# Scores of three cross-attentions as pairs of 64-row products in four PSUM banks

## The chip, the cores and the metric

The kernel runs on one core of a Trainium2 chip. The metric is the device time in microseconds (us) of one execution; the time before is the median of three runs. TensorE is called PE, its weight loads PEld, VectorE DVE, ScalarE ACT, GpSimd POOL.

## The reference

Four gated layers follow each other on x of 4 x 512 tokens by 128 features. Each has a cross-attention to a context of 77 keys and a feed-forward part. The change concerns the cross-attentions of layers 0, 1 and 2, each with 16 heads of 8 features:

```python
x = x + tanh(g_xattn[i]) * xattn_i(layernorm(x), ctx, ctx)
# xattn_i, heads split off q, k and v (layer 0: q, k, v are its inputs themselves)
attn = softmax(einsum('bhnd,bhsd->bhns', q, k) * scale)   # layer 0: a mask is added first
out  = einsum('bhns,bhsd->bhnd', attn, v)                 # heads joined again
out  = out @ W_out + b_out                                # layer 0: relu on top
```

Layers 1 and 2 make q, k and v by products with weights and a bias, layer 0 has none of these and its scale is 1. The feed-forward parts, among them the mixture of heads of layer 0, and layer 3 are not touched.

## The kernel before

`cross_attention` (from line 118) runs three times, as l0x (masked, with relu), l1x and l2x (with weights), and each run is a stage of its own with a barrier of all engines behind it (lines 100 to 106). The 2048 tokens are 16 tiles of 128. Keys and values are first spread out so that one product serves all heads: `k_bd` holds on row 8h + d the keys of head h, zero elsewhere, 16 x 77 = 1232 columns per batch; `v_bd` does the same for the values in ten chunks of 128 key rows (the last has 80), with a column of ones per head, which gives the softmax's sum.

The order of the work is written out by hand: each engine has its own `step(k, s)` that handles several tiles at once in fixed order, tile k, k - 1, k - 2 and the tile after next, and semaphores join the engines (a `after(engine, semaphore, count)` is a wait). PE's step (lines 214 to 262) does, in order: two score products of tile k into banks 0 and 1 of `ps_s`; turn xn of tile k + 1 (line 223, into `bank_a`); turn mixed of tile k - 2 (line 226, into `bank_b`); turn the ten chunks of the probabilities of tile k - 1 (line 232, into `ps_p`); the output product of tile k - 2 (line 242, in l0x a second one for the bias at line 244); the third score product of tile k; the query product of tile k + 1 (line 250, not in l0x); the weighted values of tile k - 1 (line 260, into `bank_b`, ten chunks). Every f32 product is two instructions on PE, a turn is one.

The heads are cut into three groups, each with one product on all 128 rows into a bank of its own:

```python
groups = [(0, 6), (6, 6), (12, 4)]                     # line 175
product = bank_a[:, 256:256 + D] if relu else ps_s[:, 2, PAD - D:]
nc.tensor.matmul(ps_s[:, j, 0:n * KEYS], q_t[:, s, :], k_bd[:, k // TPB, h:h + n, :],
                 start=True, stop=True).then_inc(scored, 1)      # line 211
```

So the output product's place is `bank_a` in l0x, from which ACT makes relu (line 307), and the end of the third score bank in l1x and l2x, from which DVE reads it directly when it adds to x (line 369).

ACT's step (lines 282 to 314): copy x turned (`x_t`, line 286), copy mixed turned (`m_t`, line 290), copy the turned probabilities in four pieces (`p_t`, lines 295 to 298), the query with its bias (line 302), relu in l0x (line 307), xn of tile k + 2 (line 310), the exponential over all 1232 columns (line 314). DVE's step (lines 335 to 387): per group the maximum (line 350) and the difference (line 356); in l0x it adds the mask (line 345) and POOL makes the difference (line 410); then it updates x of tile k - 2 and its statistics (lines 369 to 378), and divides the weighted values of tile k - 1 by their sums (`mixed`, lines 381 and 384). POOL also closes the normalisation's statistics (lines 418 and 420).

The mixture of heads, the stage behind l0x, already has products on 64 rows, two on the lower and two on the upper half, in the same order of code (lines 1374 to 1379):

```python
for half_at in range(0, SEQ, SEQ // 2):
    for r in range(2):
        rows = slice(r * MD, (r + 1) * MD)
        last = nc.tensor.matmul(score_bank(2 * p + r)[:, half_at:half_at + SEQ // 2],
                                q_t[rows, c, q * P:(q + 1) * P], k_t[rows, c, half_at:half_at + SEQ // 2],
                                start=True, stop=True)
```

Of the kernel before, what the change touches and what calls it, by code (L numbers as in the profile page):

```python
# [21 lines left out]
P = 128  # L22
D = 128
# [94 lines left out]
def cross_attention(nc, g, name, scale, gate, out_bias, weights=None, masked=False, relu=False, sync=None):  # L118
# [6 lines left out]
    wo = g.w[name + "_wo"]  # L125
    with stage(nc) as ctx:
# [29 lines left out]
        ps_s = ps("ps_s", [P, 3, PAD])  # L156
        ps_p = ps("ps_p", [P, 12, P])
        bank_a = ps("bank_a", [P, PAD])
# [16 lines left out]
        groups = [(0, 6), (6, 6), (12, 4)]  # L175
        delta_free = relued if relu else x_added

        product = bank_a[:, 256:256 + D] if relu else ps_s[:, 2, PAD - D:]
        scores_read = added_mask if masked else shifted
        v_turned = [ps_p[:, 0:CHUNKS, :], ps_s[:, :, :].rearrange("p a (c t) -> p (a c) t", t=P)[:, 0:CHUNKS, :]]  # L180
# [5 lines left out]
        def _(pe):  # L186
            if name in g.loaded:
                pe.wait_ge(g.loaded[name], g.count[name])
            if weights:
                for dst, n in ((bank_a, "wk"), (bank_b, "wv")):  # L190
                    nc.tensor.matmul(dst[:, 0:BATCH * KEYS], weights[n], g.ctx_t[:, :, :], start=True, stop=True).then_inc(kv_made, 1)
# [15 lines left out]
            def scores(k, s, j):  # L207
                h, n = groups[j]
                after(pe, q_kept, k + 1)
                after(pe, scores_read, (k - 1) * 3 + j + 1)  # L210
                nc.tensor.matmul(ps_s[:, j, 0:n * KEYS], q_t[:, s, :], k_bd[:, k // TPB, h:h + n, :],
                                 start=True, stop=True).then_inc(scored, 1)

            def step(k, s):
                if within(k, TILES):
                    scores(k, s, 0)
                    scores(k, s, 1)
                if within(k + 1, TILES):
                    after(pe, xn_made, k + 2)
                    if relu:  # L220
                        after(pe, delta_free, k - 2)
                    after(pe, q_kept, k + 1)
                    nc.tensor.transpose(bank_a[:, 0:P], xn[:, 1 - s, :], g.ident).then_inc(x_moved, 1)
                if within(k - 2, TILES):
                    after(pe, mixed_made, k - 1)
                    nc.tensor.transpose(bank_b[:, 256:256 + P], mixed[:, s, :], g.ident).then_inc(m_moved, 1)
                if within(k - 1, TILES):
                    after(pe, exped, k)
                    after(pe, p_kept, (k - 1) * 4)
                    for c in range(CHUNKS):  # L230
                        n = P if c < CHUNKS - 1 else LAST
                        last = nc.tensor.transpose(ps_p[0:n, c, :], probs[:, 1 - s, c * P:c * P + n], g.ident)
                        if c in (3, 7, CHUNKS - 1):
                            last.then_inc(p_moved, 1)
                if within(k - 2, TILES):
                    after(pe, m_kept, k - 1)
                    after(pe, delta_free, k - 2)
                    if not relu:
                        after(pe, scores_read, (min(k, TILES) if known(k) else k) * 3)
                    elif within(k + 1, TILES):  # L240
                        after(pe, x_kept, k + 2)
# [4 lines left out]
                if within(k, TILES):  # L246
                    scores(k, s, 2)
                if weights and within(k + 1, TILES):
                    after(pe, x_kept, k + 2)
                    nc.tensor.matmul(bank_a[:, P:2 * P], weights["wq"], x_t[:, 1 - s, :], start=True,  # L250
                                     stop=True).then_inc(q_made, 1)
                if within(k - 1, TILES):
                    after(pe, m_kept, k - 1)
# [13 lines left out]
        def _(act):  # L267
# [3 lines left out]
            if weights:  # L271
                for i, (src, n) in enumerate(((bank_a, "bk"), (bank_b, "bv"))):
# [1940 lines left out]
```

## Time and profile before

| | |
|---|---|
| median of 3 runs | 1509.57 us (1507.4 to 1509.85) |
| the profiled execution, its own time | 1511.17 us |
| its span, first to last instruction | 1508.9 us |
| mean granted clock of PE | 0.931 |
| PE busy | 1301.1 us, 86% of the span |
| DVE, ACT, POOL busy | 910.8, 710.9, 648.6 us |

The steps of the three cross-attentions lie at about 36 to 137, 652 to 761 and 830 to 937 us of the span. A line of the timeline has the start of a group of like instructions, the time from the first start to the last end, the engine, the line of the kernel, the operation with what it writes and reads, shapes and count, and in brackets how long the engine stood idle before it and what ended that. Matmuls are pipelined, so each record is longer than the distance to the next start. The clock column is the granted clock of TensorE, 1.00 for 2.4 GHz and 0.50 for 1.2 GHz.

### The profile page before, as it was taken

How to read it: one execution, taken by the hardware profiler on the slowest of the kernel's cores; microseconds unless marked ns; L12 is line 12 of the kernel's file. 1: busy time of each engine (PE TensorE's matmuls, PEld its weight loads, DVE VectorE, ACT ScalarE, POOL GpSimd, SP SyncE). 2: the span in 40 equal slices, each digit the busy share in tenths (PEclk: the TensorE clock that was granted, in tenths of full speed). 3: DMA queues.
4: the chain of work that ended last, by engine and by line, in shares of the span. 5: the costliest groups of instructions: out<-in, count | busy, mean ns of one | idle time of the engine just before them, and what ended most of it. 6: DMA issues, size and time to landing. Idle time of an engine off the chain costs nothing. (4 is left out here: it accounts for less than half of the span.)

```text
span 1508.9 us, 22844 instructions
## 1 busy us (share of the span) xinstructions
PE 1301.1 (86%) x7398; PEld 898.9 (60%) x7398; DVE 910.8 (60%) x2060; ACT 710.9 (47%) x1860; POOL 648.6 (43%) x706
## 2 busy tenths in 40 slices
PE   2997999999999999589986998798988870799994
PEld 2786457557547547468843786343444330799994
DVE  5775767777776875667745675667674540244443
ACT  2564467467557547356622564235444440344440
POOL 4453653872782782621104121000356567255550
PEclk9998999999999999779986999899999995799997
DMA  6930000000000000000000000000011100777866
GB/s 231 415 134 1 0 1 2 1 1 2 1 1 2 1 1 2 1 1 1 1 1 0 1 1 1 1 1 0 27 58 53 42 27 5 263 289 282 291 225 258
DMA packets 42395, 99.03 MB, mean 66 GB/s; under 512 B 8534, under 2 KB 24634, under 8 KB 41640
## 3 DMA queue, kind: packets, MB, share of 16 engines
q1 hardware_dynamic: 31272, 83.36, 14.7%
q0 software_dynamic: 8704, 13.17, 2.6%
q8 instruction: 61, 1.00, 0.3%
q10 hardware_dynamic: 2304, 1.05, 0.2%
q14 instruction: 54, 0.44, 0.1%
HBM read 67.06 MB, written 35.23 MB: 68 GB/s over the span
## 5 line engine op out<-in xcount | busy, mean ns | idle before, releaser
L1439 PE MATMUL moh_banks<-sb_moh_wp,moh_x_t 128*128 128x512 f32 x480 | 221.2, 603 | 3.6 <-ACT moh_prod L1515 3.2
L1684 DVE TENSOR_TENSOR moh_prod<-moh_banks,moh_gated 128x1024 f32<-128x1024 f32 x96 | 117.0, 1219 | 57.0 <-PE moh_banks L1439 45.0
L1439 PEld LDWEIGHTS moh_banks<-sb_moh_wp,moh_x_t 128*128 128x128 f32 x480 | 87.1, 192 | 96.9 <-issue 83.6
L1008 POOL DMA_INDIRECT buffers<-mx_rows,mx_slot_u x128 | 125.6, 981 | 40.4 <-issue 40.4
L1201 DVE TENSOR_TENSOR ex_hid<-ex_ps,ex_sil 128x480 f32<-128x480 f32 x64 | 42.1, 658 | 137.0 <-PE ex_ps L1120 114.0
L1120 PE MATMUL ex_ps<-ex_x_t,ex_w 128*128 128x160 f32 x768 | 117.2, 303 | 0.5 <-DMA ex_w<-in_l_experts 0.5
L1515 ACT ACTIVATE moh_prod<-moh_banks,moh_gated 128x64 f32<-128x64 f32 x384 | 83.9, 329 | 67.1 <-PE moh_banks L1439 41.6
L1674 DVE TENSOR_REDUCE moh_ntop<-moh_banks 128x1 f32<-128x512 f32 x120 | 77.2, 685 | 62.8 <-PE moh_banks L1377 62.5
L1732 POOL TENSOR_TENSOR moh_half<-moh_spread 128x640 f32<-128x640 f32 x32 | 50.3, 1582 | 142.6 <-DVE moh_spread L1666 142.6
L1120 PEld LDWEIGHTS ex_ps<-ex_x_t,ex_w 128*128 128x128 f32 x768 | 108.4, 193 | 1.0 <-DMA ex_w<-in_l_experts 0.9
L1524 ACT ACTIVATE moh_probs<-moh_banks,moh_ntop 128x512 f32<-128x512 f32 x120 | 81.7, 687 | 47.5 <-DVE moh_ntop L1674 47.5
L1233 POOL DMA_INDIRECT chosen<-ex_out,ex_rows x80 | 79.1, 988 | 31.5 <-POOL ex_pad_p L1231 18.4
L958 DVE TENSOR_TENSOR mx_part<-mx_ps_u,mx_act_out 128x512 f32<-128x512 f32 x64 | 44.2, 690 | 75.6 <-PE mx_ps_u L639 39.2
L750 ACT ACTIVATE mx_act_out<-mx_ps_g 128x512 f32<-128x512 f32 x80 | 47.2, 594 | 85.6 <-PE mx_ps_g L637 85.4
L1754 POOL TENSOR_TENSOR moh_total<-moh_total,moh_prod 128x512 f32<-128x512 f32 x64 | 84.2, 1316 | 7.1
L990 POOL TENSOR_TENSOR norm<-norm,consts 128x4 f32<-128x4 f32 x8 | 8.2, 1030 | 166.6 <-DVE norm L878 148.1
L1390 PE MATMUL moh_banks<-consts,moh_probs 128*128 128x128 f32 x512 | 70.1, 279 | 2.5 <-DVE moh_prod L1684 1.6
L637 PE MATMUL mx_ps_g<-mx_x_t,sb_moe_wg 128*128 128x512 f32 x136 | 71.3, 606 | 0.0
L1377 PE MATMUL moh_banks<-moh_k_t,moh_q_t 64*128 64x256 f32 x480 | 68.9, 401 | 2.1 <-ACT moh_probs L1524 2.1
L1543 ACT COPY moh_p_t<-moh_banks 128x512 f32<-128x512 f32 x128 | 68.8, 597 | 4.1 <-PE moh_banks L1390 4.1
L639 PE MATMUL mx_ps_u<-mx_x_t,sb_moe_wu 128*128 128x512 f32 x136 | 70.7, 602 | 0.0
L675 PE MATMUL mx_sum_t<-mx_hidden,sb_moe_wd 128*128 128x512 f32 x136 | 70.6, 600 | 0.0
(394 smaller groups left out, 3026.4 us busy)
## 6 DMA issues: line engine op xcount, KB each, us to landing
ex_w<-in_l_experts SPq DMA_DIRECT2D x64, 576.0 KB, 6.9
chosen<-zero_rows SPq DMA_DIRECT2D x16, 512.0 KB, 14.8
ex_w<-chosen SPq DMA_DIRECT2D x16, 512.0 KB, 7.5
buffers<-no_tokens SPq DMA_DIRECT2D x10, 772.0 KB, 23.6
ex_rows<-buffers SPq DMA_DIRECT2D x16, 482.5 KB, 4.0
sb_moh_wp<-in_moh_wp SPq DMA_DIRECT2D x1, 3840.0 KB, 18.5
buffers<-mx_rows,mx_slot_u POOLq DMA_INDIRECT x128, 2.4
chosen<-ex_out,ex_rows POOLq DMA_INDIRECT x80, 4.7
```

The costliest lines, as they stand in the source:

```text
L637: nc.tensor.matmul(ps_g[s][:, :], wg[:, u, :], xs, start=True, stop=True).then_inc(gate_made, 1)
L639: nc.tensor.matmul(ps_u[s][:, :], wu[:, u, :], xs, start=True, stop=True).then_inc(up_made, 1)
L675: nc.tensor.matmul(sum_t[:, :], w["moe_wd" if b < BATCH else "l3_wd"][:, u, :], hidden[:, (k - 1) % 2, :], start=i == 0, stop=i == n - 1). ...
L1008: nc.gpsimd.indirect_dma_start(g.buffers[:, :], bass.IndirectOffsetOnAxis(ap=slot_u[:, s, j, k:k + 1], axis=0), rows[:, s, j, k, :], None, ...
L1120: last = nc.tensor.matmul(bank[s][:, c, :], w[:, e % RING, first + c, :], x_t[:, q % 2, i * CAP:(i + 1) * CAP], start=True, stop=True)
L1233: nc.gpsimd.indirect_dma_start(g.chosen[:, :], bass.IndirectOffsetOnAxis(ap=rows[:, q % RG, n, D:D + 1].bitcast(U32), axis=0), out[:, n, : ...
L1439: nc.tensor.matmul(banks[:, e, :], x_t[:, b % 2, j, :], w["moh_wp"][:, kind * ME + e, :], start=True, stop=True).then_inc(projected, 1)
L1515: last = nc.scalar.mul(prod[:, m % 2, 0, h * MD:(h + 1) * MD], banks[:, 0, h * MD:(h + 1) * MD], gated[:, j, 1 if kind == 0 else 0, h, 0:1])
L1524: nc.scalar.activation(probs[:, u % 4, :], score_bank(u)[:, :], ACT.Exp, bias=ntop[:, u % 4:u % 4 + 1], accum_out=sums[:, q, h:h + 1]).the ...
L1674: nc.vector.tensor_reduce(ntop[:, u % 4:u % 4 + 1], score_bank(u)[:, :], AX.X, ALU.max, negate=True).then_inc(topped, 1)
L1684: nc.vector.tensor_tensor(prod[:, s, e:e + width, :].rearrange("p e (h d) -> p e h d", h=MH), banks[:, e:e + width, :].rearrange("p e (h d ...
L1754: nc.gpsimd.tensor_tensor(dst, dst, prod[:, s, e, :], ALU.add).then_inc(summed, 1)
```

## The change

The scores of a tile become four products of four heads each (308 columns), two on rows 0 to 63 (heads 0 to 7) and two on rows 64 to 127, each into a bank of its own; `k_bd` is zero outside a head's rows, so the numbers are the same. For a fourth bank in `ps_s`, `bank_a` goes. What lay there moves: x turned and mixed turned go to the two free places of `ps_p`, the query product takes the place of mixed turned, and the output product goes to `bank_b` beside the weighted values, in all three stages. ACT now copies it to `rel` in l1x and l2x too (in l0x with relu as before), and DVE reads `rel`. PE's order changes: all four score products at the head of the step, mixed before x, eight chunks of the probabilities before the output product and two behind it, and a wait on that copy before the weighted values. ACT's order: the copy of the output product between the first two pieces of the probabilities, the query before the last two. DVE, POOL (in l0x) and the exponential work in two parts of 616 columns, one for each pair of banks, instead of three (the exponential: one).

The parts of the diff that carry this; a line of only "..." marks what is left out:

```diff
+    PER = HEADS // 4
+    ROWS = P // 2
+    WIDE = PER * KEYS
...
-        ps_s = ps("ps_s", [P, 3, PAD])
+        ps_s = ps("ps_s", [P, 4, PAD])
         ps_p = ps("ps_p", [P, 12, P])
-        bank_a = ps("bank_a", [P, PAD])
...
-        product = bank_a[:, 256:256 + D] if relu else ps_s[:, 2, PAD - D:]
+        turned_x, turned_m = ps_p[:, 10, :], ps_p[:, 11, :]
+        query = turned_m
+        product = bank_b[:, 256:256 + D]
...
-            def scores(k, s, j):
-                h, n = groups[j]
+            def scores(k, s, b):
                 after(pe, q_kept, k + 1)
-                after(pe, scores_read, (k - 1) * 3 + j + 1)
-                nc.tensor.matmul(ps_s[:, j, 0:n * KEYS], q_t[:, s, :], k_bd[:, k // TPB, h:h + n, :],
-                                 start=True, stop=True).then_inc(scored, 1)
+                after(pe, scores_read, (k - 1) * 2 + b + 1)
+                for r in range(2):
+                    rows, h = slice(r * ROWS, (r + 1) * ROWS), 2 * PER * r + PER * b
+                    nc.tensor.matmul(ps_s[:, 2 * b + r, 0:WIDE], q_t[rows, s, :], k_bd[rows, k // TPB, h:h + PER, :],
+                                     start=True, stop=True).then_inc(scored, 1)
 
             def step(k, s):
                 if within(k, TILES):
                     scores(k, s, 0)
                     scores(k, s, 1)
+                after(pe, p_kept, min((k - 1) * 4, TILES * 4))
+                if within(k - 2, TILES):
+                    after(pe, mixed_made, k - 1)
+                    nc.tensor.transpose(turned_m, mixed[:, s, :], g.ident).then_inc(m_moved, 1)
                 if within(k + 1, TILES):
                     after(pe, xn_made, k + 2)
-                    if relu:
-                        after(pe, delta_free, k - 2)
-                    after(pe, q_kept, k + 1)
-                    nc.tensor.transpose(bank_a[:, 0:P], xn[:, 1 - s, :], g.ident).then_inc(x_moved, 1)
-                if within(k - 2, TILES):
-                    after(pe, mixed_made, k - 1)
-                    nc.tensor.transpose(bank_b[:, 256:256 + P], mixed[:, s, :], g.ident).then_inc(m_moved, 1)
-                if within(k - 1, TILES):
-                    after(pe, exped, k)
-                    after(pe, p_kept, (k - 1) * 4)
-                    for c in range(CHUNKS):
+                    nc.tensor.transpose(turned_x, xn[:, 1 - s, :], g.ident).then_inc(x_moved, 1)
+
+                def turn_probs(lo, hi):
+                    for c in range(lo, hi):
                         n = P if c < CHUNKS - 1 else LAST
                         last = nc.tensor.transpose(ps_p[0:n, c, :], probs[:, 1 - s, c * P:c * P + n], g.ident)
                         if c in (3, 7, CHUNKS - 1):
                             last.then_inc(p_moved, 1)
+                if within(k - 1, TILES):
+                    after(pe, exped, 2 * k)
+                    turn_probs(0, 8)
                 if within(k - 2, TILES):
                     after(pe, m_kept, k - 1)
-                    after(pe, delta_free, k - 2)
-                    if not relu:
-                        after(pe, scores_read, (min(k, TILES) if known(k) else k) * 3)
-                    elif within(k + 1, TILES):
-                        after(pe, x_kept, k + 2)
+                    after(pe, relued, k - 2)
                     last = nc.tensor.matmul(product, m_t[:, s, :], wo, start=True, stop=not relu)
                     if relu:
                         last = nc.tensor.matmul(product, g.ident, out_bias, start=False, stop=True)
                     last.then_inc(out_made, 1)
-                if within(k, TILES):
-                    scores(k, s, 2)
+                if within(k + 1, TILES):
+                    after(pe, x_kept, k + 2)
+                if within(k - 1, TILES):
+                    turn_probs(8, CHUNKS)
                 if weights and within(k + 1, TILES):
-                    after(pe, x_kept, k + 2)
-                    nc.tensor.matmul(bank_a[:, P:2 * P], weights["wq"], x_t[:, 1 - s, :], start=True,
-                                     stop=True).then_inc(q_made, 1)
+                    nc.tensor.matmul(query, weights["wq"], x_t[:, 1 - s, :], start=True, stop=True).then_inc(q_made, 1)
                 if within(k - 1, TILES):
-                    after(pe, m_kept, k - 1)
+                    after(pe, relued, k - 1)
...
-                    after(act, q_made if weights else scored, k if weights else k * 3)
-                    nc.scalar.copy(x_t[:, 1 - s, :], bank_a[:, 0:P]).then_inc(x_kept, 1)
+                    after(act, q_made if weights else scored, k if weights else k * 4)
+                    nc.scalar.copy(x_t[:, 1 - s, :], turned_x).then_inc(x_kept, 1)
                 if within(k - 2, TILES):
                     after(act, m_moved, k - 1)
                     after(act, out_made, k - 3)
-                    nc.scalar.copy(m_t[:, s, :], bank_b[:, 256:256 + P]).then_inc(m_kept, 1)
+                    nc.scalar.copy(m_t[:, s, :], turned_m).then_inc(m_kept, 1)
+
+                def keep(i):
+                    after(act, p_moved, (k - 1) * 3 + i + 1)
+                    nc.scalar.copy(p_t[:, 1 - s, i * 4:i * 4 + 4, :], ps_p[:, i * 4:i * 4 + 4, :]).then_inc(p_kept, 1)
                 if within(k - 1, TILES):
                     after(act, pv_made, k - 2)
-                    for i in range(2):
-                        after(act, p_moved, (k - 1) * 3 + i + 1)
-                        nc.scalar.copy(p_t[:, 1 - s, i * 4:i * 4 + 4, :], ps_p[:, i * 4:i * 4 + 4, :]).then_inc(p_kept, 1)
+                    keep(0)
+                if within(k - 2, TILES):
+                    after(act, out_made, k - 1)
+                    after(act, x_added, k - 3)
+                    if relu:
+                        nc.scalar.activation(rel[:, s, :], product, ACT.Relu).then_inc(relued, 1)
+                    else:
+                        nc.scalar.copy(rel[:, s, :], product).then_inc(relued, 1)
+                if within(k - 1, TILES):
+                    keep(1)
+                if weights and within(k + 1, TILES):
+                    after(act, q_made, k + 2)
+                    after(act, scored, k * 4)
+                    nc.scalar.activation(q_t[:, 1 - s, :], query, ACT.Identity, bias=weights["bq"]).then_inc(q_kept, 1)
+                if within(k - 1, TILES):
                     after(act, p_moved, k * 3)
                     nc.scalar.copy(p_t[:, 1 - s, 8, :], ps_p[:, 8, :]).then_inc(p_kept, 1)
                     nc.scalar.copy(p_t[0:LAST, 1 - s, 9, :], ps_p[0:LAST, 9, :]).then_inc(p_kept, 1)
-                if weights and within(k + 1, TILES):
-                    after(act, q_made, k + 2)
-                    after(act, scored, k * 3)
-                    nc.scalar.activation(q_t[:, 1 - s, :], bank_a[:, P:2 * P], ACT.Identity,
-                                         bias=weights["bq"]).then_inc(q_kept, 1)
-                if relu and within(k - 2, TILES):
-                    after(act, out_made, k - 1)
-                    after(act, x_added, k - 3)
-                    nc.scalar.activation(rel[:, s, :], product, ACT.Relu).then_inc(relued, 1)
                 if within(k + 2, TILES):
                     after(act, x_moved, k + 1)
                     nc.scalar.activation(xn[:, s, :], g.x[:, k + 2, :], ACT.Identity, scale=g.norm[:, k + 2, 1:2],
                                          bias=centre[:, k + 2:k + 3]).then_inc(xn_made, 1)
                 if within(k, TILES):
-                    after(act, shifted, (k + 1) * 3)
-                    nc.scalar.activation(probs[:, s, :], probs[:, s, :], ACT.Exp, scale=scale).then_inc(exped, 1)
+                    for b in range(2):
+                        after(act, shifted, k * 2 + b + 1)
+                        pr = probs[:, s, :].rearrange("p (r b c) -> p b r c", r=2, b=2)[:, b, :, :]
+                        nc.scalar.activation(pr, pr, ACT.Exp, scale=scale).then_inc(exped, 1)
...
+                        wide = [P, 2, PER, KEYS]
+                        pr = probs[:, s, :].rearrange("p (r b h k) -> p b r h k", r=2, b=2, k=KEYS)[:, b, :, :, :]
+                        src = ps_s[:, 2 * b:2 * b + 2, 0:WIDE].rearrange("p r (h k) -> p r h k", k=KEYS)
+                        highest = top[:, s, :].rearrange("p (r b h) -> p b r h", r=2, b=2)[:, b, :, :]
+                        after(dve, scored, k * 4 + 2 * b + 2)
                         if masked:
-                            nc.vector.tensor_tensor(pr[:, h:h + n, :], src[j], g.mask[:, k, None, :].to_broadcast([P, n, KEYS]),
+                            nc.vector.tensor_tensor(pr, src, g.mask[:, k, None, None, :].to_broadcast(wide),
                                                     ALU.add).then_inc(added_mask, 1)
-                            after(dve, added_mask, k * 3 + j + 1)
-                            after(dve, shifted, (k - 1) * 3)
-                            src[j] = pr[:, h:h + n, :]
-                        nc.vector.tensor_reduce(top[:, s, h:h + n], src[j], AX.X, ALU.max).then_inc(topped, 1)
-
-                    def shift(j):
-                        h, n = groups[j]
+                            after(dve, added_mask, k * 2 + b + 1)
+                            after(dve, shifted, (k - 1) * 2)
+                            src = pr
+                        nc.vector.tensor_reduce(highest, src, AX.X, ALU.max).then_inc(topped, 1)
                         if not masked:
-                            after(dve, topped, k * 3 + j + 1)
-                            nc.vector.tensor_tensor(pr[:, h:h + n, :], src[j], top[:, s, h:h + n, None].to_broadcast([P, n, KEYS]),
-                                                    ALU.subtract).then_inc(shifted, 1)
-                    maximum(0)
-                    maximum(1)
-                    shift(0)
-                    shift(1)
-                    maximum(2)
-                    shift(2)
+                            after(dve, topped, k * 2 + b + 1)
+                            nc.vector.tensor_tensor(pr, src, highest[:, :, :, None].to_broadcast(wide), ALU.subtract).then_inc(shifted, 1)
...
-                    after(dve, relued if relu else out_made, t + 1)
+                    after(dve, relued, t + 1)
```

## Rows read from the trace of the kernel before

**Rows 1.** The page: its first line.

```profile
span 1508.9 us, 22844 instructions
```

**Rows 2.** Table by stretches, l0x then l1x: length, PE, PEld, DVE, ACT, POOL busy, PEclk.

```profile
48.90:134.20 85.30, 85.21 (x589) 71.38 (x588) 65.62 (x183) 49.87 (x124) 47.12 (x70) 1.00 0.46 188
672.20:748.20 76.00, 76.00 (x522) 63.41 (x522) 57.65 (x162) 46.28 (x110) 14.84 (x38) 1.00 0.01 1
```

**Rows 3.** Timeline of PE, one step of l1x: start, us, engine, line, operation.

```profile
702.55 1.80 PE L211 MATMUL l1x_ps_s<-l1x_k_bd,l1x_q_t 128*128 128x462 f32 x4
704.19 0.27 PE L223 MATMUL l1x_bank_a<-consts,l1x_xn 128*128 128x128 f32 x1
704.30 0.27 PE L226 MATMUL l1x_bank_b<-consts,l1x_mixed 128*128 128x128 f32 x1
704.40 1.25 PE L232 MATMUL l1x_ps_p<-consts,l1x_probs 128*128 128x128 f32 x10
705.50 0.39 PE L242 MATMUL l1x_ps_s<-sb_l1x_wo,l1x_m_t 128*128 128x128 f32 x2
705.72 0.68 PE L211 MATMUL l1x_ps_s<-l1x_k_bd,l1x_q_t 128*128 128x308 f32 x2
706.24 0.38 PE L250 MATMUL l1x_bank_a<-l1x_x_t,sb_l1x_wq 128*128 128x128 f32 x2
706.46 2.33 PE L260 MATMUL l1x_bank_b<-l1x_v_bd,l1x_p_t 128*128 128x144 f32 x20
708.64 0.63 PE L211 MATMUL l1x_ps_s<-l1x_k_bd,l1x_q_t 128*128 128x462 f32 x1
```

**Rows 4.** Timeline of PE in the mixture of heads, two places with 64-row products.

```profile
205.34 1.13 PE L1377 MATMUL moh_heads<-moh_k_t,moh_q_t 64*128 64x256 f32 x8
206.41 1.12 PE L1439 MATMUL moh_banks<-sb_moh_wp,moh_x_t 128*128 128x512 f32 x2
...
210.80 1.02 PE L1439 MATMUL moh_banks<-sb_moh_wp,moh_x_t 128*128 128x512 f32 x2
211.75 1.14 PE L1377 MATMUL moh_banks<-moh_k_t,moh_q_t 64*128 64x256 f32 x8
```

**Rows 5.** Timeline of ACT in the same step of l1x.

```profile
704.50 0.27 ACT L286 COPY l1x_x_t<-l1x_bank_a 128x128 f32<-128x128 f32 x1 [1.88 <-PE l1x_bank_a L223]
704.66 0.27 ACT L290 COPY l1x_m_t<-l1x_bank_b 128x128 f32<-128x128 f32 x1
...
707.47 1.23 ACT L314 ACTIVATE l1x_probs<-l1x_probs 128x1232 f32<-128x1232 f32 x1
```

**Rows 6.** Timeline of ACT, then of PE, at the last tile of l1x.

```profile
758.23 0.27 ACT L290 COPY l1x_m_t<-l1x_bank_b 128x128 f32<-128x128 f32 x1 [3.44 <-PE l1x_bank_b L226]
...
758.55 0.72 PE L242 MATMUL l1x_ps_s<-sb_l1x_wo,l1x_m_t 128*128 128x128 f32 x2 [0.36 <-ACT l1x_m_t L290]
```

**Rows 7.** Timeline of PE, one step of l0x: the bias product.

```profile
82.47 0.39 PE L244 MATMUL l0x_bank_a<-sb_l0x_bo,consts 128*128 128x128 f32 x2
```

**Rows 8.** Timeline of DVE in the same step of l1x.

```profile
703.03 0.29 DVE L384 TENSOR_TENSOR l1x_mixed<-l1x_bank_b,l1x_inv 128x128 f32<-128x128 f32 x1
703.68 1.35 DVE L350 TENSOR_REDUCE l1x_top<-l1x_ps_s 128x6 f32<-128x462 f32 x2 [0.35 <-PE l1x_ps_s L211]
704.94 1.18 DVE L356 TENSOR_TENSOR l1x_probs<-l1x_ps_s,l1x_top 128x462 f32<-128x462 f32 x2
...
707.35 0.34 DVE L369 SCALAR_TENSOR_TENSOR x<-l1x_ps_s,tanh,x 128x128 f32<-128x128 f32 x1
...
708.07 0.18 DVE L378 BATCH_NORM_AGGREGATE l1x_mv<-l1x_bn 128x2 f32<-128x6 f32 x1
```

**Rows 9.** Table by stretches, first step of l1x: length, PE busy, granted clock.

```profile
654.50:659.67 5.17, 5.12 (x9) 0.50 0.00 0
```

**Rows 10.** End of l1x: PE timeline; then stretch, length, PE busy, granted clock.

```profile
751.72 0.42 PE L226 MATMUL l1x_bank_b<-consts,l1x_mixed 128*128 128x128 f32 x1 [0.68 <-DVE l1x_mixed L384]
...
751.83:755.25 3.42, 3.42 (x17) 0.50 0.00 0
```

More of the change, by code:

```diff
@@ L173, in cross_attention @@
         block = ctx.enter_context(nc.Block())
-        groups = [(0, 6), (6, 6), (12, 4)]
-        delta_free = relued if relu else x_added
-        product = bank_a[:, 256:256 + D] if relu else ps_s[:, 2, PAD - D:]
+        turned_x, turned_m = ps_p[:, 10, :], ps_p[:, 11, :]
+        query = turned_m
+        product = bank_b[:, 256:256 + D]
         scores_read = added_mask if masked else shifted
-        v_turned = [ps_p[:, 0:CHUNKS, :], ps_s[:, :, :].rearrange("p a (c t) -> p (a c) t", t=P)[:, 0:CHUNKS, :]]
+        v_turned = [ps_p[:, 0:CHUNKS, :], ps_s[:, 0:3, :].rearrange("p a (c t) -> p (a c) t", t=P)[:, 0:CHUNKS, :]]
         if sync:
@@ L189, in _ @@
             if weights:
-                for dst, n in ((bank_a, "wk"), (bank_b, "wv")):
+                for dst, n in ((ps_s[:, 3, :], "wk"), (bank_b, "wv")):
                     nc.tensor.matmul(dst[:, 0:BATCH * KEYS], weights[n], g.ctx_t[:, :, :], start=True, stop=True).then_inc(kv_made, 1)
@@ L271, in _ @@
             if weights:
-                for i, (src, n) in enumerate(((bank_a, "bk"), (bank_b, "bv"))):
+                for i, (src, n) in enumerate(((ps_s[:, 3, :], "bk"), (bank_b, "bv"))):
                     act.wait_ge(kv_made, i + 1)
@@ L337, in step @@
                     after(dve, p_moved, (k - 1) * 3)
-                    pr = probs[:, s, :].rearrange("p (h k) -> p h k", h=HEADS)
-                    src = [ps_s[:, j, 0:n * KEYS].rearrange("p (h k) -> p h k", k=KEYS) for j, (h, n) in enumerate(groups)]
-                    def maximum(j):
-                        h, n = groups[j]
-                        after(dve, scored, k * 3 + j + 1)
+                    for b in range(2):
+                        wide = [P, 2, PER, KEYS]
[3 more added lines that the diff above has]
+                        after(dve, scored, k * 4 + 2 * b + 2)
@@ L350, in maximum @@
-                        nc.vector.tensor_reduce(top[:, s, h:h + n], src[j], AX.X, ALU.max).then_inc(topped, 1)
-                    def shift(j):
-                        h, n = groups[j]
-                        if not masked:
-                            after(dve, topped, k * 3 + j + 1)
-                            nc.vector.tensor_tensor(pr[:, h:h + n, :], src[j], top[:, s, h:h + n, None].to_broadcast([P, n, KEYS]),
-                                                    ALU.subtract).then_inc(shifted, 1)
@@ L369, in step @@
                     nc.vector.scalar_tensor_tensor(
-                        g.x[:, t, :], rel[:, s, :] if relu else product, gate, g.x[:, t, :],
+                        g.x[:, t, :], rel[:, s, :], gate, g.x[:, t, :],
                         ALU.mult, ALU.add).then_inc(x_added, 1)
@@ L406, in step @@
                 if masked and within(k, TILES):
-                    pr = probs[:, s, :].rearrange("p (h k) -> p h k", h=HEADS)
-                    for j, (h, n) in enumerate(groups):
-                        after(pool, topped, k * 3 + j + 1)
-                        nc.gpsimd.tensor_tensor(pr[:, h:h + n, :], pr[:, h:h + n, :], top[:, s, h:h + n, None].to_broadcast([P, n, KEYS]),
+                    for b in range(2):
+                        pr = probs[:, s, :].rearrange("p (r b h k) -> p b r h k", r=2, b=2, k=KEYS)[:, b, :, :, :]
+                        highest = top[:, s, :].rearrange("p (r b h) -> p b r h", r=2, b=2)[:, b, :, :]
+                        after(pool, topped, k * 2 + b + 1)
+                        nc.gpsimd.tensor_tensor(pr, pr, highest[:, :, :, None].to_broadcast([P, 2, PER, KEYS]),
                                                 ALU.subtract).then_inc(shifted, 1)
```

## Prediction

> **What bounds the kernel now.** The total comes first: the span of the profiled execution [rows 1], whose own time is 1511.17 us, 2.3 us more than the span and 1.6 us above the median of 1509.57. I work out a difference in microseconds and take it off the median. The change touches three of the stages, the cross-attentions l0x, l1x and l2x, which run one after another with a barrier behind each, so a microsecond saved in one is a microsecond of the total. I cut the steady part of l0x and of l1x out as stretches [rows 2]: PE is busy all the time, at the full granted clock (1.00), while in l1x DVE has 57.65 of 76.00 us of work and ACT 46.28, and in l0x POOL 47.12 of 85.30. So in these stages TensorE's own stream sets the time, and a step is what its products take.
>
> The timeline of PE over one step [rows 3] gives that step piece by piece, each from the start of one group to the start of the next: scores of the first two banks 1.64 (702.55 to 704.19), x turned 0.11, mixed turned 0.10, ten turned chunks of the probabilities 1.10, output product 0.22, third score bank 0.52, query product 0.22, weighted values 2.18 (706.46 to 708.64). Sum 6.09 us a step, no gap. Per stage there are 16 tiles; the first step fills the pipeline, 15 are of this kind.
>
> **What the change does, part by part.**
>
> *Score products.* Out go 1232 columns on 128 rows (462, 462, 308): 1.64 + 0.52 = 2.16 us a step. In come four products of 308 columns on 64 rows, two on the lower and two on the upper half of the array. An f32 product is recorded as two instructions, so there are eight. The two third-bank instructions need 0.52 us for 616 columns, 0.84 ns a column [rows 3], so eight of 308 one behind another are 2.08 us, and four pairs side by side 1.04. Which it is I take from another stage of this kernel, the mixture of heads, which multiplies in 64-row pairs already [rows 4]: eight instructions of 256 columns would be 1.73 us in a row and 0.86 in pairs; from the first to the next full-height product are 1.07 us (205.34 to 206.41). They do overlap. Not all of it is free: the two full-height products behind take 1.12 us where the same two take 1.02 elsewhere, 0.10 more; and in front of the other group the last 512 columns end at 210.80 + 2 x 0.43 = 211.66 and the pairs begin at 211.75, 0.09 later. So going in and out costs 1.07 + 0.10 + 0.09 - 0.86 = 0.40 us, and the new group 1.04 + 0.40 = 1.44 us. The step falls by 0.72 to 5.37 us, if nothing waits. The Trainium skill, "TensorEngine Tiling (Array Packing)", Key Properties, has a rule against this change: a switch of the tiling mode drains TensorE. The trace agrees, with those 0.40 us; without that cost the 45 steps would be worth 18 us more.
>
> *The new wait.* The output product now lies in the bank of the weighted values, so PE may not start the weighted values before ACT has copied the product to SBUF (the wait on relued for this tile). In l1x and l2x this copy is new (before, DVE read the product from PSUM), in l0x it was there but nobody on PE waited for it at that point. I lay out the new order from the step's start, with the pieces above: scores to 1.44, mixed turned to 1.55, x turned to 1.66, eight chunks (0.11 each) to 2.53, output product to 2.75, last two chunks to 2.97, query product to 3.19, then the weighted values. ACT is not late for the output product: x is turned at 1.55, its record is 0.27 long and ACT begins 0.04 after such an end (704.19 + 0.27, 704.50) [rows 3, 5], so x_t starts at 1.86, m_t 0.16 later, done at 2.29. The output product's two records end 0.39 after their start, at 2.92; the copy runs from 2.96 to 3.23 (0.27 as for m_t); PE's weight load follows ACT's end by 0.05 (758.23 + 0.27, 758.55) [rows 6], and the first product streams 0.10 after that: 3.38 instead of 3.19. The weighted values come 0.19 us late, the step is **5.56 us** and gains 0.53. In l0x there is no query product, and the output product has a second half for the bias, 0.22 more [rows 7]: it ends at 3.14, the copy at 3.45, the values start at 3.60 instead of 3.19. The step there is **5.78 us** and gains 0.31.
>
> *What else must keep up.* DVE works in two pieces of 616 elements instead of 462, 462, 308. A piece of 616 is bounded from above by 4/3 of the 462 form (two maxima 1.35, two differences 1.18 [rows 8]): 0.85 and 0.79. From the first pair of banks, complete at about 0.98, four such operations end at 4.3; the update of x behind them takes 0.9 (707.35 to 708.07 + 0.18) and ends at 5.2, before the values end at 5.56. That leaves 0.3 us, so DVE is covered, but it is the next to be late. The mixed tile is ready 0.77 after the step's start (703.03 + 0.29 against 702.55), when PE is still at the scores. ACT gains a copy (0.27) and splits the exponential of 1.23 us [rows 5]; a second start costs between nothing and the 0.27 of a small copy. With 3.7 us a step before (46.28 / 76.00 x 6.09), it stays under 4.3, and the second half of the exponential ends near 6.1, needed for the turned chunks of the next step at 5.56 + 1.66 = 7.2. POOL's differences in l0x cover the same 1232 elements in two starts instead of three, within 3.4 us of work a step (47.12 / 85.30 x 6.09). Those three are costed at nothing because PE's step covers them. The wait for the copies of the probabilities moves ahead of the two turns; the last of these copies ends near 4.3 of the step before, so it holds nothing up. Fewer, larger waits on DVE and POOL free nothing that PE waits for.
>
> *Ends.* Behind the last scores the copy lies on the path of the last tile in l1x and l2x: 0.27 + 0.09, and the late values of the last step 0.19; in l0x 0.41. Together 1.5 us lost. The first step runs at the 1.2 GHz level in l1x (0.50 up to 659.67 [rows 9]); its score products shrink by about 1 us there, and a clock that came up 3.4 us later (as long as the low stretch in [rows 10]) would cost up to 1.7. I take nothing for it and plus or minus 1.5 us per stage.
>
> **Sum.** 30 x 0.53 + 15 x 0.31 - 1.5 = 19 us. 1509.6 - 19 = **1490.5 us**.
>
> **Rivals.** (a) *No stall.* If ACT's copy is hidden, the steps gain the full 0.72: 45 x 0.72 = 32 us, 1478. For it: a copy of 0.27 is short. Against it: the layout above, where PE has only two chunks and the query product to fill.
>
> (b) *The clock falls now and then.* After the last scores of l1x PE did the weighted values, stood idle for 0.68 us and was given 0.50 from 751.83 to 755.25 [rows 10]. The new step puts a stall and the in-and-out of the pairs right around the weighted values, which is the same company, most of all in l0x. A stretch of 3.4 us at half the clock costs up to 1.7 us. Six of them leave 1501. Against it: the old steps, with the same weighted values, never fell.
>
> (c) *The clock falls in every step*, the slower end. Place: the weighted values and the stall. Price: 1.7 us a fall. It decides from one fall in three steps on, as a step gains 0.53; with one in each of 45 steps the time is 1490.5 + 76 = 1567. The Trainium skill, "TensorE: Matmul & The Clock Gate", Part 4, says that transposes do not bring the full clock on; by that rule the step, which keeps its twelve transposes and loses score columns, comes nearer to this case. The trace differs in part: from 751.83 PE did ten transposes and some products at half the clock, and was at 1.00 again from 755.25.
>
> (d) *The halves do not run side by side.* Then the change doesn't do what it says: 2.08 + 0.40 instead of 2.16, 0.32 us more a step, and the stalls of 0.19 and 0.41 on top: 30 x 0.51 + 15 x 0.73 = 26 us slower, 1536. Against it stand the pairs of the mixture of heads, written in the same order.
>
> (e) *DVE becomes the bound*, at 6.09 or near: no change. Against it: 4.6 us of work a step (57.65 / 76.00 x 6.09).
>
> **Chances.** Forecast 0.66 (1486 to 1496 by the uncertainty of 0.1 us a step), (a) 0.10, (b) 0.12, (c) 0.05, (d) 0.04, (e) 0.03. Faster by over 0.2% (3 us, about what a measurement can tell) are the first two and nearly all of (b): 0.87; within 0.2%: (e) and the rest of (b), 0.04; slower 0.09. The range takes in (a) at its lower end and (b) at its upper: 1479 to 1503.
>
> **What would show it.** In the changed profile: steps of 5.56 us in l1x and l2x and 5.78 in l0x; score instructions starting two by two, some 1.4 us from the first to mixed being turned; PE waiting for ACT's copy before the weighted values, about 0.2 and 0.4 us; the granted clock at 1.00 through the steps; DVE idle before its reciprocal. Wrong it would be if score instructions start one by one, if the clock in the steps is under 1.00, or if PE's longest wait is for DVE.

## The result, and the profile after

The change takes 1500.92 us (median of 4, 1500.43 to 1502.38) against 1509.71 (1507.4 to 1510.74) for the kernel before on the same chip: a ratio of 0.9945, 95% interval 0.9928 to 0.9963. It is faster by 8.8 us. I forecast 19.

The page of the changed kernel, its first line and the busy time of the engines; the span was 1508.9 us [rows 1]:

```profile
span 1499.5 us, 22929 instructions
...
PE 1287.2 (86%) x7494; PEld 896.2 (60%) x7494; DVE 900.3 (60%) x1964; ACT 718.8 (48%) x1940; POOL 645.7 (43%) x690
```

The step that answers to [rows 3], timeline of PE in l1x:

```profile
704.06 1.31 PE L213 MATMUL l1x_ps_s<-l1x_k_bd,l1x_q_t 64*128 64x308 f32 x8
705.30 0.33 PE L223 MATMUL l1x_ps_p<-consts,l1x_mixed 128*128 128x128 f32 x1
705.47 0.27 PE L226 MATMUL l1x_ps_p<-consts,l1x_xn 128*128 128x128 f32 x1
705.58 1.04 PE L231 MATMUL l1x_ps_p<-consts,l1x_probs 128*128 128x128 f32 x8
706.45 0.39 PE L240 MATMUL l1x_bank_b<-sb_l1x_wo,l1x_m_t 128*128 128x128 f32 x2
706.67 0.38 PE L231 MATMUL l1x_ps_p<-consts,l1x_probs 128*128 128x128 f32 x2
706.89 0.39 PE L249 MATMUL l1x_ps_p<-l1x_x_t,sb_l1x_wq 128*128 128x128 f32 x2
707.19 2.43 PE L258 MATMUL l1x_bank_b<-l1x_v_bd,l1x_p_t 128*128 128x144 f32 x20
709.55 0.53 PE L213 MATMUL l1x_ps_s<-l1x_k_bd,l1x_q_t 64*128 64x308 f32 x2
```

From 704.06 to 709.55 are 5.49 us; 5.56 was forecast. Eight score instructions take 1.24 us to the next group, and the values start 0.30 behind the query product, a group that takes 0.22. What they wait for stands in the timeline of ACT, in that of PEld for a step of l0x, and in that of DVE, which answers to [rows 8]:

```profile
706.87 0.27 ACT L302 COPY l1x_rel<-l1x_bank_b 128x128 f32<-128x128 f32 x1
```

```profile
90.49 1.66 PEld L258 LDWEIGHTS l0x_bank_b<-l0x_v_bd,l0x_p_t 128*128 128x128 f32 x14 [0.41 <-ACT l0x_rel L300]
```

```profile
709.66 0.26 DVE L378 RECIPROCAL l1x_inv<-l1x_bank_b 128x16 f32<-128x16 f32 x1 [0.68 <-PE l1x_bank_b L258]
```

PE waits for ACT's copy of the output product, and DVE stands idle before its reciprocal, so it isn't the bound.

Where the gain is missing shows when the span is cut at the first score product of each tile (us, from the timelines of PE; "behind" is from a stage's last such start to the next stage's first, or to the end):

| | before | after | difference | forecast |
|---|---|---|---|---|
| up to l0x | 37.24 | 37.63 | +0.39 | 0 |
| l0x, 15 intervals | 90.74 | 92.78 | +2.04 | -4.65 |
| l1x, 15 intervals | 90.59 | 83.71 | -6.88 | -7.95 |
| l2x, 15 intervals | 91.66 | 83.11 | -8.55 | -7.95 |
| behind l0x | 526.57 | 528.34 | +1.77 | +0.5 |
| behind l1x | 86.48 | 88.68 | +2.20 | +0.5 |
| behind l2x | 585.63 | 585.24 | -0.39 | +0.5 |
| span | 1508.9 | 1499.5 | -9.4 | -19 |

l1x and l2x together gave about what was forecast (15.43 for 15.9 us), but by two errors that cancel: their 26 steady intervals together gained 1.8 us more than at 0.53 each, and the four before these (the first two of each stage) 2.2 less. l0x, where 4.65 us were to be gained, lost 2.04. Its intervals were 4.48, 7.16 and 13 of 6.08; they are 3.23, 9.93, 7.73, seven of 5.72, 7.34, 7.35 and three of 5.72. The table by stretches (length, busy time of PE, PEld, DVE, ACT, POOL, granted clock, DMA share, GB/s) says why:

```profile
37.60:55.00 17.40, 16.32 (x65) 12.32 (x66) 9.32 (x14) 6.32 (x16) 5.81 (x5) 1.00 1.02 419
58.50:98.50 40.00, 38.96 (x309) 33.10 (x308) 30.59 (x77) 26.13 (x71) 21.69 (x27) 1.00 0.74 299
99.40:102.80 3.40, 3.40 (x17) 2.65 (x14) 3.10 (x4) 1.02 (x3) 1.27 (x2) 0.50 0.01 2
102.80:106.20 3.40, 3.25 (x27) 2.96 (x28) 1.22 (x6) 2.67 (x7) 1.91 (x3) 1.00 0.02 5
106.20:109.60 3.40, 3.40 (x16) 2.31 (x15) 2.73 (x6) 0.43 (x2) 0.72 (x1) 0.50 0.00 0
...
658.76:669.40 10.64, 9.82 (x38) 6.87 (x38) 6.21 (x8) 4.76 (x13) 0.91 (x2) 0.50 0.00 0
...
747.90:771.80 23.90, 15.87 (x48) 10.91 (x48) 6.46 (x26) 5.48 (x12) 1.88 (x5) 0.50 0.00 1
```

The clock fell in two steps of l0x (99.4 and 106.2); each cost 1.62 us (7.34 - 5.72). In l1x it stayed at 0.50 for 10.64 us after the first score product, where it was 5.17 [rows 9]. The first row prints 1.00, but the products in it ran at the lower level, as the timeline of PE shows:

```profile
37.63 2.42 PE L213 MATMUL l0x_ps_s<-l0x_k_bd,l0x_x_t 64*128 64x308 f32 x8 [0.45 <-ACT l0x_x_t L284]
...
40.87 2.42 PE L213 MATMUL l0x_ps_s<-l0x_k_bd,l0x_x_t 64*128 64x308 f32 x8 [0.40 <-ACT l0x_x_t L284]
...
44.34 2.40 PE L231 MATMUL l0x_ps_p<-consts,l0x_probs 128*128 128x128 f32 x10 [0.64 <-ACT l0x_probs L321]
46.53 4.35 PE L258 MATMUL l0x_bank_b<-l0x_v_bd,l0x_p_t 128*128 128x144 f32 x20
50.80 2.42 PE L213 MATMUL l0x_ps_s<-l0x_k_bd,l0x_x_t 64*128 64x308 f32 x8
```

Score groups of 2.42 us where a step at the full clock has 1.31, values of 4.35 for 2.43: the clock's records first rise to 1.00 at 55.0, where they did at 41.9 before. Behind the last scores of l1x (answering to [rows 10]) the fall comes at 747.9, and the values of the last tile run at half the clock from end to end, where they took 2.70 before (timeline of PE):

```profile
748.68 0.45 PE L223 MATMUL l1x_ps_p<-consts,l1x_mixed 128*128 128x128 f32 x1 [0.77 <-DVE l1x_mixed L381]
...
751.62 4.51 PE L258 MATMUL l1x_bank_b<-l1x_v_bd,l1x_p_t 128*128 128x144 f32 x20
```

My theory: the steps gain as forecast, and the clock takes about half of it back, since it comes up later in the first steps and falls around the stall in l0x and behind the last scores. The rivals: the pairs cost more than thought, or the new waits do, with the clock only a companion. What follows tests them.

### The profile page after: what moved, and what is told of

Its sections match the earlier page's. It is cut to its first block and busy times, and to the rows that moved or that the text cites. A ratio compares the mean times of both kernels' runs of the same rounds, so it can differ in the third digit from the quotient of the medians.

```text
span 1499.5 us, 22929 instructions
## 1 busy us (share of the span) xinstructions
PE 1287.2 (86%) x7494; PEld 896.2 (60%) x7494; DVE 900.3 (60%) x1964; ACT 718.8 (48%) x1940; POOL 645.7 (43%) x690
## 5 line engine op out<-in xcount | busy, mean ns | idle before, releaser
L1231 POOL DMA_INDIRECT chosen<-ex_out,ex_rows x80 | 79.1, 989 | 31.5 <-POOL ex_pad_p L1229 18.3
```

The lines of the kernel that those rows point to most:

```text
L1231: nc.gpsimd.indirect_dma_start(g.chosen[:, :], bass.IndirectOffsetOnAxis(ap=rows[:, q % RG, n, D:D + 1].bitcast(U32), axis=0), out[:, n, : ...
```

## The experiments

The experiments ran in three sets, each on a chip of its own; the kernel before took 1510.27 us beside e1 to e4, 1509.96 beside e5 to e8 and 1509.76 beside e9 and e10, so the sets can be compared to about half a microsecond. Unread products are products of constants into a free place in PSUM that nobody reads; they leave the computation as it is.

**e1_full_rows: the new order and waits, without pairs.**

```diff
-                    rows, h = slice(r * ROWS, (r + 1) * ROWS), 2 * PER * r + PER * b
+                    rows, h = slice(0, P), 2 * PER * r + PER * b
```

> The changed kernel, but each of the four score products goes over all 128 rows of the array (308 columns each, the same banks, the same order and waits), so nothing runs side by side and the array is not split. Theory (the pairs bring the gain of a step, and shorter score work is also what delays the clock): steps of l1x near 6.2 us instead of 5.49 (scores of 2.08 us from first product to the next group), no faster than before; the granted clock is at 1.00 about 5 us after the first score product of l1x, as before (5.1), not 10.6. Total 1510 to 1518. Rival (the reordering brings the gain of a step): steps below 5.8.

1527.56 us, ratio 1.0118 (1.0097 to 1.0139); the total is a miss. The timeline of PE in l1x:

```profile
699.96 2.32 PE L213 MATMUL l1x_ps_s<-l1x_k_bd,l1x_q_t 128*128 128x308 f32 x8
702.11 0.27 PE L223 MATMUL l1x_ps_p<-consts,l1x_mixed 128*128 128x128 f32 x1
...
703.95 2.43 PE L258 MATMUL l1x_bank_b<-l1x_v_bd,l1x_p_t 128*128 128x144 f32 x20
706.22 2.32 PE L213 MATMUL l1x_ps_s<-l1x_k_bd,l1x_q_t 128*128 128x308 f32 x8
```

The step is 6.27 (706.22 less 699.96, rounded), 6.50 in l0x: the new order costs 0.19 and 0.42 over 6.08, the stalls forecast at 0.19 and 0.41. Over the intervals that makes 10.4 us, and what lies ahead of, between and behind the stages' intervals grew by another 5.4, which I had not foreseen; nothing here took that apart. The pairs take 0.78 off in both (6.27 to 5.49, 6.50 to 5.72). The clock rose 4.8 us after the first score product in l0x and 3.9 in l1x, with the same waits: the late rise belongs to the pairs. The stall in l0x is the same too (PE's weight load waits 0.41 us for ACT's copy, as in the change), and yet all its 13 steady intervals took 6.50: with full-height scores the clock did not fall in the steps.

**e2_warm_after, e3_warm_before: unread products before and in the first steps,** in the change and in the kernel before: two behind each turn of the values, two ahead of the first step, and those in the steps -1, 0 and 1.

```diff
+                nc.tensor.matmul(bank_b[:, 0:BATCH * KEYS], g.ident, g.ctx_t[:, :, :], start=True, stop=True)
...
+                filler(2)
+            if weights:
+                pe.wait_ge(kv_kept, 2)
...
+            filler(2)
...
+                if known(k) and k in (-1, 0, 1):
+                    filler(5 if k == 1 else 1)
```

> The changed kernel with products that nobody reads (308 columns, into the bank of the weighted values, not used then) on PE while it would stand idle: two behind each turn of the values, two ahead of the first step, one in each of the steps -1 and 0, five in step 1. Theory (the steps gain what was forecast, and the missing 10 us are the first steps at 1.2 GHz, two falls in l0x, and the last steps): the clock is at 1.00 before the first score product in all three stages, the first two intervals of l0x shrink from 13.2 us together (3.2 + 9.9) to 9 or less, and the total falls by 7 to 11 us, to 1490 to 1494. Rival (the first steps are long because of the new order and its waits): intervals as before within 1 us, total 1498 to 1502.

> The kernel before, with the same unread products in the same places. Theory: the kernel before was already at full clock some 5 us after its first score product, so it wins less than the changed one: 3 to 6 us, total 1504 to 1507, and the difference to the changed kernel with these products is 13 to 17 us. Rival: it wins as much as the changed kernel does, and the difference stays at 9.

e2: 1495.22, ratio 0.9908 (0.9887 to 0.993), just outside what I expected. e3: 1507.6, 0.9982 (0.9972 to 0.9992), just outside too, as is the difference of 12.4 us between the two. The change gained 5.7 us, the kernel before 2.7. In e2 the clock was up before the first score product of all three stages, and the first interval of l0x fell from 3.23 to 2.02. But its first two came to 10.46 together, where I had expected 9 or less, and the second stayed long in l1x, 8.42, by my own hand, as e2's timeline of PE shows:

```profile
659.57 2.76 PE L196 MATMUL l1x_bank_b<-sb_ctx_t,consts 128*128 128x308 f32 x10
662.16 1.25 PE L241 MATMUL l1x_ps_p<-consts,l1x_probs 128*128 128x128 f32 x10
```

Five products stood in front of the turned chunks for 2.6 us. In e3 the same interval is 8.37, where the kernel before had 5.93: they held it back as well.

**e7_warm_light: the same with one unread product there (two in l0x).**

> As the changed kernel with unread products at the start, but in step 1 only one of them (two in l0x) where it had five, which held PE's turned chunks up by 2.6 us. Theory (the late clock is what the first steps lose): the clock at 1.00 before the first score product, the interval from step 1 to step 2 of l1x and l2x 6.0 to 6.8 us instead of 8.4, total 1488 to 1492. Rival (the first steps are bound by the chain of DVE and ACT at any clock): the total stays at 1495.

1486.86, ratio 0.9842 (0.9822 to 0.9862): 14 us below the change, and lower than expected. The kernel before was not run with this lighter form. Timeline of PE at the start of l1x:

```profile
657.06 1.31 PE L221 MATMUL l1x_ps_s<-l1x_k_bd,l1x_q_t 64*128 64x308 f32 x8 [0.46 <-ACT l1x_q_t L320]
...
659.92 0.79 PE L221 MATMUL l1x_ps_s<-l1x_k_bd,l1x_q_t 64*128 64x308 f32 x4 [0.46 <-ACT l1x_q_t L320]
...
662.13 0.68 PE L196 MATMUL l1x_bank_b<-sb_ctx_t,consts 128*128 128x308 f32 x2
662.65 1.25 PE L243 MATMUL l1x_ps_p<-consts,l1x_probs 128*128 128x128 f32 x10
```

The intervals are 2.87 and 6.36, against 4.44 and 7.95. But the profiled run, at 1490.91 the slowest of four (lowest 1482.43), had six intervals of 7.33 to 7.35 in l0x: with the start mended, the clock still falls within the steps.

**e4_old_first_layer: the old cross-attention for l0x, the new one for l1x and l2x.**

> The changed kernel for l1x and l2x, the old one for l0x. Theory: l0x loses in its first steps and by two falls of the clock what its steady steps gain, so the total is that of the change or a little less, 1497 to 1501. Rival (l0x brings its share of 15 x 0.36 = 5 us): 1504 to 1507.

1496.73, ratio 0.9909 (0.989 to 0.9929): 4.2 us below the change, just under what I expected. In the profiled runs the first score product of l1x comes at 654.59 for 658.76, so 4.2 of the 5.9 us between the two spans lie ahead of it: the part in l0x is a loss, as the table above has it.

**e6_stall_filled: two unread 128-column products in the stall of l0x.**

```diff
+                if relu and 2 <= k < TILES:
+                    after(pe, p_kept, (k - 1) * 4 + 1)
+                    for _ in range(2):
+                        nc.tensor.matmul(ps_p[:, 0, :], g.ident, g.ident, start=True, stop=True)
```

> The changed kernel, with two unread products of 128 columns on PE in the stall ahead of the weighted values, in l0x alone. Theory (the idle stall lets the clock fall in l0x): the steady steps stay at 5.72, the two intervals of 7.3 us are gone, total 3 us lower, 1496 to 1499. Rival: the two long intervals stay, total as the change, 1500 to 1502.

1493.04, ratio 0.9897 (0.9874 to 0.992), lower than expected. The table by stretches for l0x, columns as above, now without a fall:

```profile
48.70:134.00 85.30, 84.39 (x705) 75.97 (x705) 62.50 (x161) 54.74 (x144) 44.42 (x56) 1.00 0.47 191
```

The steps are 5.75 to 5.76, slightly longer than the 5.72 of the change, and all alike from the third interval on; the second is 8.69 for 9.93, as the clock rose at 48.5. All 15 take 86.73 us for 92.78. Of these 6.05 us, 3.2 are the second and third interval, where the clock rose ahead of the first unread product of l0x (52.95): they are not the edit's. The two falls that are gone make up another 3.2, and the ten other steps lost 0.3. So filling the stall gains nothing in a step at the full clock; what it can save is the falls around it.

**e5_product_late: the output product last before the values, in a place of `ps_p`.** PE then doesn't wait for its copy.

```diff
-        product = bank_b[:, 256:256 + D]
+        product = ps_p[:, 0, :]
...
+                    after(pe, p_kept, min((k - 1) * 4 + 1, 4 * TILES))
+                    last = nc.tensor.matmul(product, m_t[:, s, :], wo, start=True, stop=not relu)
```

> The changed kernel with the new wait taken off the path of PE: the output product is made last before the weighted values, into the first place of the turned probabilities (free once ACT has copied the first four chunks), and ACT copies it behind the query, while PE does the weighted values. Theory (the stall ahead of the weighted values costs 0.19 us a step in l1x and l2x and 0.41 in l0x, and it is what lets the clock fall in l0x): steps of 5.3 us in all three, no fall of the clock inside the steps of l0x, total 1486 to 1491. Rival 1 (the clock falls in l0x because the scores are shorter, stall or not): steps of 5.3, falls stay, 1490 to 1494. Rival 2 (something behind the stall is the bound, DVE or ACT): steps stay above 5.4, 1496 or more.

1491.37, ratio 0.9872 (0.9853 to 0.989), just above the range expected. Steps 5.42 in l1x and l2x, 5.65 in l0x, longer than expected, since another wait took the place of the one removed. It shows best in l0x, in the timeline of PEld:

```profile
83.57 0.30 PEld L248 LDWEIGHTS l0x_ps_p<-sb_l0x_wo,l0x_m_t 128*128 128x128 f32 x2 [0.34 <-ACT l0x_p_t L293]
```

PE now waits for ACT's first copy of the chunks, whose place the product takes. The clock fell in no step of l0x, but its first three intervals were as in the change (3.23, 9.94, 7.75): stall and start are two matters.

**e9_drain_after, e10_drain_before: one unread product in each of the two steps behind the last scores,** in the change and in the kernel before (there into bank 0).

```diff
+                if known(k) and k >= TILES:
+                    after(pe, scores_read, 2 * TILES)
+                    filler(1, ps_s[:, 3, :])
```

> The change plus one unread 308-column product in each of the two steps behind the last scores of a stage. Theory (the gaps behind the last scores grew by about 2 us a stage because PE stands idle 0.77 us there and does the last turns and values at half the clock): the half-clock stretches at 137.0 to 140.4 and from 747.9 on disappear until the feed-forward part begins, 1.7 us in l0x and about 3 in l1x come back, and the time is 1494 to 1498. Rival (the gaps are longer because of the copy of the output product on the path of the last tile): the clock is repaired but the time stays within 1 us of the change, 1500 to 1502. First steps as in the change.

> The same unread products in the kernel before. Theory: there the clock fell only once between the last scores and the last x, from 751.83 to 755.25, so at most 1.7 us come back: 1507.5 to 1509.5 where the kernel before is at 1510. Rival (the unread products shorten the end of any stage, whatever the clock): as much as in the change, 1504 to 1507.

e9: 1498.51 (1491.11 to 1501.85), ratio 0.9922 (0.9893 to 0.9951), an interval that includes the change's 0.9945: on the total, inconclusive. e10: 1509.05, 0.9998 (0.9989 to 1.0008): nothing. The timeline of PE shows what became of the end of l1x in e9:

```profile
747.33 0.76 PE L196 MATMUL l1x_ps_s<-sb_ctx_t,consts 128*128 128x308 f32 x2
748.25 0.30 PE L230 MATMUL l1x_ps_p<-consts,l1x_mixed 128*128 128x128 f32 x1 [0.15 <-DVE l1x_mixed L388]
...
750.00 2.43 PE L265 MATMUL l1x_bank_b<-l1x_v_bd,l1x_p_t 128*128 128x144 f32 x20
```

PE's idle time is 0.15 for 0.77, the values take 2.43 for 4.51, and the stretch behind l1x is 83.44 in e9 and 83.33 in e10. With the clock held, change and kernel before are equal there, so the 2.20 us in the table are the clock's, not the copy's. In e4 and e6, too, where the end of l1x is as in the change, the clock fell later, the last values took 2.43 and the stretch 84.91 and 84.63, less than the 86.48 before. Behind l0x nothing came of it: the clock fell at 136.5 all the same, and the stretch stayed at 528.26.

**e8_late_warm_drain: e5, e7 and e9 together.**

> The late output product, the unread products at the start, and one more unread product (308 columns) on PE in each of the last two steps, where it waits for the divided values. Theory (the terms add): steps of 5.3, full clock from the first score product to the last step, total 1477 to 1483. Rival (the filled places are covered by other chains): 1485 or more.

1476.52 (1473.06 to 1479.13), just below what I expected, ratio 0.9783 (0.9765 to 0.9801): 33 us below the kernel before, the best version here. One step of l0x still fell (7.24).

## Why the prediction was right in its sign and wrong in its size

- *The score products.* The pairs overlap. They save 0.78 us a step where I had 0.72: half of e1's 2.15 (702.11 less 699.96), 1.08, would be saved at no cost, so going in and out costs 0.30, not 0.40. The Trainium skill, "TensorEngine Tiling (Array Packing)", Key Properties, has it that a mode switch drains TensorE; the trace agrees, with those 0.30 us.
- *The new wait.* Named and sized rightly: 0.19 and 0.42 measured by e1 against 0.19 and 0.41. Rival (a), no stall, is out.
- *Steps.* 5.49 and 5.72 for 5.56 and 5.78. DVE is covered, with 0.68 us of idle time for my 0.3, and next to be late was not DVE but ACT (e5). Rivals (d) and (e) are out.
- *First steps: the step that failed.* "I take nothing for it and plus or minus 1.5 us per stage." In l0x the first three intervals grew by 3.17 us (20.89 for 17.72), where three gained steps would have given 0.93: 4.1 us missing. I looked at the first step of l1x alone, and there at what shorter products save, although the same paragraph names the clock that comes up later. Counted from the first score product, the rise came 12.8 us later than before in l0x, 5.5 in l1x and 3.4 in l2x. All traces without unread products at the start agree: it came after 3.3 to 5.6 us in the ten stages with full-height scores (the kernel before, e1, e10 and l0x of e4) and after 8.0 to 18.3 in the fourteen with pairs (the change, e5, e6, e9 and the rest of e4).
- *Rival (b)* came true beside the forecast, and where I had said, in l0x: two falls of 1.62 us. I gave it 0.12 as an alternative; it was a term of the sum, and by the prediction's own sign, a clock under 1.00 in the steps, the forecast was wrong there. In these runs, one profile of each, falls came where pairs and a stall stood together: with both as in the change there were two in the steps of l0x (the change, e2, e9) or six (e7); e1, with the same stall and full-height scores, had none, nor had e6, with the stall filled; with e5's other, shorter wait there was none in e5 and one in e8. Rival (c) is out: l1x and l2x never fell in their steady steps. What the Trainium skill, "TensorE: Matmul & The Clock Gate", Part 4, says of transposes, that they do not bring the full clock on, would have favoured it; with twelve turns in each step, 13 of the 15 intervals of l1x took 5.49 us at the full clock.
- *Ends.* 1.5 us lost were forecast. The stretches ahead of, between and behind the stages' intervals lost 3.97. The clock's part of that is shown by e9 and e10 behind l1x. Behind l0x its share is not shown: e6 came to 526.72 there, but so, nearly, did e7 (526.98), whose end of l0x is that of the change (528.34).

The sum: 6.7 us missing in l0x (-4.65 to +2.04), 0.5 in l1x and l2x, 2.5 between the stages: 9.7, which but for rounding is what the span gained less than forecast (9.4 for 19.05). The step gains of 0.59 and 0.36 for 0.53 and 0.31 are inside these figures and hid part of what the clock cost.

Two things stay open. Whether the clock rises late because the pairs are shorter or because each fills half of the array was not separated: e1 differs in both. And the moments at which the clock turns are not fixed by a stage's own code: l1x is the same in the change, e4 and e6, but its second interval is 7.95, 6.84 and 6.72, the clock falls 5.5, 11.1 and 10.9 us behind the start of its last scores, and the stretch from there is 88.68, 84.91 and 84.63. The Trainium skill, "TensorE: Matmul & The Clock Gate", Part 1, has it that the number of slow products at a kernel's start differs from run to run; these rows agree for the start of a stage. So a part of each difference between two kernels here is where the clock happened to turn; in the profiled runs e6 is 5.3 us below the change in l1x and behind it, which its edit does not touch.

## What to carry to other kernels

When an edit makes TensorE's products shorter, cost the steady step and the clock apart: find the moment at which the granted clock rises in each stage and falls behind it, and ask what will move it. A stall of a few tenths is worth more than its length if the clock falls around it, and a few unread products in the fill (a stage's first steps), the stall and the drain (its last steps) can be cheaper than the half-clock steps that they prevent. Here the fill gave 14 us in the total; what stall and drain gave by themselves rests on single profiles. Try them one place at a time, and short: five in front of needed work gave back much of what they had won.

## What the runs showed of the hardware that was not expected

With pairs the clock stayed low from the first score product of l0x at 37.63 to 55.0, with PE busy for 16.32 of 17.40 us; in the kernel before it rose 4.6 us after the first score product. The same unread products moved the change by 5.7 us (e2) and the kernel before by 2.7 (e3); what the lighter form of e7 would give the kernel before is open. And the falls come in differing numbers: none in e5's and e6's steps of l0x, two in the change, six in e7's profiled run, so one profile doesn't settle how many a kernel has.
